# Projections of q and k as three float32r passes, and the splitting of the feed-forward weights as stages of its own

**Profile.** The page is one execution under the profiler, slowest core; times in us unless marked ns, Lnnn a source line. Parts: engine busy times, 40 slices in busy tenths (PEclk is TensorE's granted clock), DMA queues, the critical chain, the costliest instruction groups (busy, mean ns, idle before and its releaser), DMA issues.

```text
span 507.9 us, 9038 instructions
## 1 busy us (share of the span) xinstructions
PE 474.8 (93%) x3115; PEld 330.5 (65%) x3145; DVE 341.2 (67%) x786; ACT 221.2 (44%) x432; POOL 311.2 (61%) x357
## 2 busy tenths in 40 slices
PE   4546999999999999999999899999999999999996
PEld 3333677777767777677767677767576766576663
DVE  6649877787778877887787846576556556454322
ACT  1111555566556665566556564323232333232231
POOL 8746445456454666567464858677676768576443
PEclk9778999999999999999999889999999999999999
DMA  7155323122352323222330040403131314040401
GB/s 212 49 129 183 100 84 96 66 98 76 95 163 84 124 82 106 87 92 72 99 103 9 5 168 0 168 1 127 63 108 82 146 43 182 6 174 14 186 1 41
DMA packets 27605, 47.29 MB, mean 93 GB/s; under 512 B 4136, under 2 KB 22600, under 8 KB 26408
## 3 DMA queue, kind: packets, MB, share of 16 engines
q1 hardware_dynamic: 26696, 44.75, 26.3%
q10 hardware_dynamic: 864, 1.97, 1.3%
HBM read 35.16 MB, written 10.63 MB: 90 GB/s over the span
## 4 chain that ended last, share of the span: by engine, by line
PE 87%; DVE 6%; issue 2%; POOL 2%; DMA 1%; SPq 1%; ACT 1%; ACTq 0%; DVEq 0%; POOLq 0%
PE ps_b L1076 14%; PE ps_s L966 11%; PE ps_o L983 10%; PE ps_s L941 10%; PE ps_s L1045 7%; PE ps_s L1047 7%; PE ps_s L1046 7%; PE ps_s L939 5%; DVE neg_mx L741 2%; PE ps_t L1008 1%; PE ps_b L916 1%; PE ps_b L917 1%; PE ps_t L995 1%; PE ps_a L1024 1%; PE ps_a L916 1%
## 5 line engine op out<-in xcount | busy, mean ns | idle before, releaser
L734 DVE TENSOR_REDUCE mx<-ps_s 128x2 f32<-128x512 f32 (+1 forms) x192 | 127.0, 686 | 48.5 <-PE ps_s L941 45.4
L574 ACT ACTIVATE probs<-ps_s 128x512 f32<-128x512 f32 x192 | 110.9, 597 | 93.8 <-PE ps_s L966 93.4
L475 POOL TENSOR_SCALAR_AFFINE_SELECT probs<-probs 128x512 f32<-128x512 f32 (+1 forms) x96 | 75.2, 790 | 79.0 <-ACT probs L574 77.3
L517 POOL TENSOR_TENSOR v_ones<-v_ones,k_apart 128x512 f32<-128x512 f32 x64 | 82.5, 1290 | 59.7 <-DVE v_ones L865 58.8
L865 DVE TENSOR_TENSOR v_ones<-turned,ps_s 128x512 f32<-128x512 f32 x80 | 54.3, 685 | 71.2 <-PE ps_s L1047 44.7
L941 PE MATMUL ps_s<-k_apart,q_all 96*128 96x512 f32 x192 | 98.0, 523 | 0.6 <-DVE mx L734 0.4
L966 PE MATMUL ps_s<-q_all,k_apart 104*128 104x128 f32 (+1 forms) x512 | 88.4, 288 | 0.0
L966 PEld LDWEIGHTS ps_s<-q_all,k_apart 104*128 104x128 f32 x512 | 79.7, 194 | 9.5 <-ACT probs L574 1.7
L623 ACT ACTIVATE turned<-ps_s 128x512 f32<-128x512 f32 x80 | 47.8, 597 | 83.7 <-PE ps_s L1047 83.7
L1045 PE MATMUL ps_s<-h_hi,wgu_hi 128*128 128x512 f32 x160 | 81.0, 506 | 0.0
L1076 PE MATMUL ps_b<-v_ones,wd_sb 128*128 128x512 f32 x160 | 78.9, 599 | 0.0
(11 more groups left out here) (139 smaller groups left out, 601.9 us busy)
## 6 DMA issues: line engine op xcount, KB each, us to landing
k_apart<-comb_rows SPq DMA_DIRECT2D x8, 2048.0 KB, 7.2
qk_rows<-hilo SPq DMA_DIRECT2D x16, 512.0 KB, 2.6
q_all<-qk_rows SPq DMA_DIRECT2D x48, 128.0 KB, 2.8
k_apart<-qk_rows SPq DMA_DIRECT2D x192, 32.0 KB
out<-x_all SPq DMA_DIRECT2D x8, 256.0 KB, 2.4
gates<-gate_rows SPq DMA_DIRECT2D x1, 1024.0 KB, 6.0
q_all<-mT SPq DMA_DIRECT2D x64, 8.0 KB
xn<-in_wgu ACTq DMA_DIRECT2D x3, 256.0 KB, 2.7
```

The lines of the kernel that those rows point to most:

```text
L475: g.affine_select(out=v, in_=v, compare_op=ALU.is_ge, fill=0.0, base=0, pattern=[[0, NA if u < NG else 2 * NA], [1, P]], channel_multiplie ...
L517: g.tensor_tensor(h, h, w.rearrange("i (t e p) -> i e t p", t=T, e=E)[:, k - NSH], ALU.mult).then_inc(hid_weighed, 1)
L574: s.activation(probs[u][:, 512 * half:512 * half + 512], ps_s[2 + r % 2][:, :], ACT.Exp, scale=SCALE).then_inc(exp_done, 1)
L734: v.reduce_max(mx[:, 1 if heads == 2 else 0, NG * a + head:NG * a + head + heads], ps_s[r % 2][:, :].rearrange("p (g q) -> p g q", g=heads ...
```

**Old kernel.**

| | before |
|---|---|
| time, median of 3 runs (lowest to highest) | 509.97 us (507.98 to 512.22) |
| profiled execution: its own time / span in the profile | 509.68 us / 507.9 us |
| mean granted clock of TensorE, share of full speed | 0.972 |
| TensorE matmuls busy | 474.8 us, 93% of the span |
| VectorE busy | 341.2 us, 67% |
| GpSimd busy | 311.2 us, 61% |
| ScalarE busy | 221.2 us, 44% |
| chain that ended last: share of TensorE | 87% |
| chain: share of VectorE / waiting for nothing shown / GpSimd | 6% / 2% / 2% |

**Reference program.**

```python
def reference(x, Wq, Wk, Wv, Wo, gate_w, we_gate, we_up, we_down, ws_gate, ws_up, ws_down, c, wmod):
    mod = (silu(c) @ wmod).reshape(16, 6, 1, 128)
    sa, ca, ga, sb, cb, gb = (mod[:, n] for n in range(6))
    ga, gb = (sign(g) * maximum(abs(g), 0.25) for g in (ga, gb))
    h = layernorm(x) * (1 + ca) + sa                 # x: 16 x 256 x 128, float32
    Q, K = rope(heads(h @ Wq)), rope(heads(h @ Wk))  # 16 heads of 8
    attn = softmax(causal(Q @ K.T / sqrt(8)))
    x = x + ga * (merge(attn @ heads(h @ Wv)) @ Wo)
    h = layernorm(x) * (1 + cb) + sb
    comb = top-2 of 8 experts, softmax weights, kept while an expert's capacity (1280) lasts
    y = sum over experts e of comb[e] * ((silu(h @ we_gate[e].T) * (h @ we_up[e].T)) @ we_down[e].T)
    sh = (silu(h @ ws_gate.T) * (h @ ws_up.T)) @ ws_down.T     # two shared experts
    return x + gb * (y + sh)
```

**Patch.** The weights for q and k (plain and turned) and the block's h1 are each split into a float32r half hi, which is a copy, and lo, what hi leaves out. ScalarE makes hi and VectorE lo, once for the weights and once a block for h1. Each q or k product becomes three float32r passes: hi x hi, hi x lo, lo x hi. The projection of v still takes h1 in float32. The loads and splits of the feed-forward weights leave on_copy and x1 and become stages named w_load, w_high, w_low and load_down, with times of their own. The times of all other stages are new too; the periods are as before. The feed-forward table, left out here, changes in the same way.

```diff
--- before.py
+++ after.py
@@ -42,56 +42,60 @@
 
 ATTENTION_PERIOD, FEED_PERIOD = 16.0, 23.6
 ONCE = {
+    "act": """
+        w_load.0 -47.64, w_load.1 -21.59, w_high.0 9.54, w_load.2 25.64, w_high.1 45.13, w_high.2 52.65,
+        w_load.3 89.92, w_high.3 122.70, w_load.4 125.26, load_down 131.42, w_high.4 181.20""",
     "dve": """
-        gate_sizes 4.50""",
+        gate_sizes 1.68""",
     "pool": """
-        clear_v.2 -22.97, mask_rows -14.72, clear_v.0 11.52, ones_rows 11.86, clear_k.1 26.93,
-        clear_v.1 30.08, clear_v.3 54.54, clear_k.2 61.44, feed_constants 74.92""",
+        mask_rows -58.19, clear_k.1 7.01, ones_rows 15.92, clear_v.0 20.22, feed_constants 20.90,
+        w_low.0 22.68, clear_v.1 24.58, clear_v.2 33.97, clear_k.2 41.47, clear_v.3 47.35, w_low.1 88.93,
+        w_low.2 101.95, w_low.3 166.53, w_low.4 259.59""",
     "sp": """
-        put_gates -31.50, load_gates 29.38""",
+        put_gates -3.19, load_gates 52.47""",
 }
 
...
 ATTENTION = {
     "pe": """
-        x_turn 0.00, qk.0 1.84, qk.1 3.52, v 10.84, max.0 32.02, max.1 32.84, max.2 33.99, max.3 34.20,
-        max.4 35.00, max.5 37.89, max.6 38.02, max.7 39.80, max.8 40.82, max.9 41.57, max.10 44.09,
-        max.11 46.72, m_turn 49.51, exp.0 54.80, exp.1 55.38, exp.2 56.14, exp.3 57.47, exp.4 58.70,
-        exp.5 59.59, values.0 59.60, exp.6 62.88, exp.7 62.96, values.1 64.02, exp.8 64.81, exp.9 66.12,
-        values.2 66.95, exp.10 67.52, exp.11 68.14, values.3 69.21, values.4 71.71, values.5 72.52,
-        o_turn 74.58, on_turn 76.42, wo 79.94""",
+        x_turn 0.00, qk.0 12.16, qk.1 12.56, v 14.59, max.0 30.40, max.1 30.46, max.2 31.59, max.3 31.89,
+        max.4 33.83, max.5 34.88, max.6 36.17, max.7 37.44, max.8 40.43, max.9 40.63, max.10 41.09,
+        max.11 41.13, m_turn 45.14, exp.0 48.40, exp.1 50.11, exp.2 51.25, exp.3 52.65, exp.4 55.11,
+        values.0 55.30, exp.5 55.47, exp.6 56.50, values.1 56.91, exp.7 57.09, exp.8 58.53, exp.9 58.94,
+        exp.10 61.02, values.2 61.16, exp.11 61.47, values.3 61.90, values.4 62.82, values.5 63.61,
+        o_turn 66.91, on_turn 73.02, wo 74.54""",
     "act": """
-        h1 0.00, v_copy 12.23, hi 14.14, m_copy 48.20, aexp.0 52.59, aexp.1 53.37, aexp.2 55.68,
-        aexp.3 58.20, aexp.4 58.24, aexp.5 60.25, aexp.6 62.32, aexp.7 63.38, aexp.8 64.10, aexp.9 64.79,
-        aexp.10 65.05, aexp.11 66.20, o_copy 72.21, on_copy 78.02""",
+        h1 0.00, h1_high 3.04, hi 11.08, v_copy 14.02, m_copy 40.47, aexp.0 46.78, aexp.1 46.91,
+        aexp.2 48.29, aexp.3 49.54, aexp.4 50.30, aexp.5 52.93, aexp.6 53.06, aexp.7 53.93, aexp.8 54.76,
+        aexp.9 56.18, aexp.10 57.08, aexp.11 57.75, o_copy 62.16, on_copy 69.43""",
     "dve": """
-        stats 0.00, norm 11.91, rope.0 18.58, rope.1 22.61, dmax.0 48.37, dmax.1 48.91, dmax.2 48.91,
-        dmax.3 48.98, dmax.4 50.04, dmax.5 52.11, dmax.6 52.12, dmax.7 52.54, dmax.8 54.84, dmax.9 55.90,
-        dmax.10 60.54, dmax.11 61.86, neg 62.62, onorm 88.22, gated 94.33""",
+        stats 0.00, norm 2.30, h1_low 13.32, rope.0 16.84, rope.1 17.11, dmax.0 34.63, dmax.1 34.84,
+        dmax.2 35.23, dmax.3 36.78, dmax.4 37.82, dmax.5 37.85, dmax.6 41.60, dmax.7 41.77, dmax.8 42.72,
+        dmax.9 42.94, dmax.10 45.58, dmax.11 46.09, neg 46.13, onorm 74.54, gated 80.70""",
     "pool": """
-        rstd 0.00, add 21.52, lo 24.20, mask.0 66.57, mask.1 70.28, mask.2 73.12, mask.3 73.85,
-        mask.4 76.77, mask.5 77.90, x1 100.72""",
+        rstd 0.00, add 17.44, lo 19.45, mask.0 57.05, mask.1 58.96, mask.2 61.77, mask.3 62.73,
+        mask.4 63.91, mask.5 65.72, x1 90.40""",
     "sp": """
-        put 0.00, get_q 9.87, get_k 15.07, m_put 37.91""",
+        put 0.00, get_q 9.02, get_k 10.03, m_put 29.84""",
 }
...
+        wqk_hi = sb("wqk_hi", [P, 2, 2 * D], F32R)
+        wqk_lo = sb("wqk_lo", [P, 2, 2 * D], F32R)
+        h1_hi = sb("h1_hi", [P, S], F32R)
+        h1_lo = sb("h1_lo", [P, S], F32R)
...
                 pool.wait_ge(gated_ready, b + 1)
                 tiles = x_all[:, NT * b:NT * b + NT, :]
                 g.tensor_tensor(tiles, gated[:, :, :], tiles, ALU.add).then_inc(x1_ready, 1)
-                part = b - FIRST_SPLIT
-                if 0 <= part < PARTS:
-                    pool.wait_ge(w_hi_done, part + 1)
-                    g.tensor_tensor(wgu_lo[:, columns(part)], raw_part(part),
-                                    wgu_hi[:, columns(part)].bitcast(F32), ALU.subtract).then_inc(w_lo_done, 1)
+
+            def w_low(_, part):
+                pool.wait_ge(w_hi_done, part + 1)
+                g.tensor_tensor(wgu_lo[:, columns(part)], raw_part(part),
+                                wgu_hi[:, columns(part)].bitcast(F32), ALU.subtract).then_inc(w_lo_done, 1)
...
+            act.wait_ge(weights_loaded, 16 * 4)
+            s.activation(wqk_hi[:, 0, :], wqkv_sb[:, 0:2 * D], ACT.Copy).then_inc(wqk_hi_done, 1)
+            act.wait_ge(wturn_ready, 2)
+            s.activation(wqk_hi[:, 1, :], wturn_sb[:, :], ACT.Copy).then_inc(wqk_hi_done, 1)
+
             def modulated(dst, src, b, which):
                 return s.activation(dst, src, ACT.Identity, scale=mod[:, b, which:which + 1],
                                     bias=mod[:, b, which + 1:which + 2])
@@ -536,9 +551,15 @@
                     act.wait_ge(mod_stored, 1)
                 else:
                     act.wait_ge(v_ready, b)
-                    act.wait_ge(qk_ready, 2 * b)
+                    act.wait_ge(h1_lo_done, b)
                 act.wait_ge(xT1_ready, b + 1)
                 modulated(h1T[:, :], ps_a[:, 0:S], b, 0).then_inc(h1_copied, 1)
+
+            def h1_high(b):
+                act.wait_ge(h1_copied, b + 1)
+                if b > 0:
+                    act.wait_ge(qk_ready, 2 * b)
+                s.activation(h1_hi[:, :], h1T[:, :], ACT.Copy).then_inc(h1_hi_done, 1)
 
...
                 s.activation(onT[:, :], ps_t[:, 0:S], ACT.Copy).then_inc(on_copied, 1)
-                part = b - FIRST_SPLIT
-                if 0 <= part < PARTS:
-                    act.wait_ge(w_loaded[part % 2], 16 * (part // 2 + 1))
-                    s.activation(wgu_hi[:, columns(part)], raw_part(part), ACT.Copy).then_inc(w_hi_done, 1)
-                part += 1
-                if part == 0:
-                    s.dma_start(wd_sb[:, :], wd).then_inc(ffn_loaded, 16)
-                if 0 <= part < PARTS:
-                    if part >= 2:
-                        act.wait_ge(w_lo_done, part - 1)
-                    s.dma_start(raw_part(part), wgu[:, columns(part)]).then_inc(w_loaded[part % 2], 16)
+
+            def load_down(_):
+                s.dma_start(wd_sb[:, :], wd).then_inc(ffn_loaded, 16)
+
+            def w_load(_, part):
+                if part >= 2:
+                    act.wait_ge(w_lo_done, part - 1)
+                s.dma_start(raw_part(part), wgu[:, columns(part)]).then_inc(w_loaded[part % 2], 16)
+
+            def w_high(_, part):
+                act.wait_ge(w_loaded[part % 2], 16 * (part // 2 + 1))
+                s.activation(wgu_hi[:, columns(part)], raw_part(part), ACT.Copy).then_inc(w_hi_done, 1)
 
...
+            for j, raw in enumerate((wqkv_sb[:, 0:2 * D], wturn_sb[:, :])):
+                dve.wait_ge(wqk_hi_done, j + 1)
+                v.tensor_tensor(wqk_lo[:, j, :], raw, wqk_hi[:, j, :].bitcast(F32), ALU.subtract
+                                ).then_inc(wqk_lo_done, 1)
             dve.wait_ge(rope_ready, 1)
+
+            def h1_low(b):
+                dve.wait_ge(h1_hi_done, b + 1)
+                if b > 0:
+                    dve.wait_ge(qk_ready, 2 * b)
+                v.tensor_tensor(h1_lo[:, :], h1T[:, :], h1_hi[:, :].bitcast(F32), ALU.subtract).then_inc(h1_lo_done, 1)
 
...
+            def split_product(dst, w_hi, w_lo, x_hi, x_lo):
+
+                mm(dst, w_hi, x_hi, start=True, stop=False)
+                mm(dst, w_hi, x_lo, start=False, stop=False)
+                return mm(dst, w_lo, x_hi, start=False, stop=True)
+
+            def gu_product(bank, i, c0):
+                return split_product(bank[:, :], wgu_hi[:, c0:c0 + I], wgu_lo[:, c0:c0 + I],
+                                     h2_hi[i % 2][:, :], h2_lo[i % 2][:, :])
+
             def qk_project(b, j):
                 bank = (ps_b, ps_a)[j]
-                pe.wait_ge(h1_copied, b + 1)
+                pe.wait_ge(h1_lo_done, b + 1)
                 if b == 0:
-                    pe.wait_ge(weights_loaded, 16 * 4)
-                    pe.wait_ge(wturn_ready, 2)
+                    pe.wait_ge(wqk_lo_done, 2)
                 elif j == 0:
                     pe.wait_ge(v_copied, 2 * b)
-                mm(bank[:, 0:S], wqkv_sb[:, D * j:D * j + D], h1T[:, :], start=True, stop=True)
-                mm(bank[:, S:2 * S], wturn_sb[:, D * j:D * j + D], h1T[:, :], start=True, stop=True
-                   ).then_inc(qk_ready, 1)
+                for o in range(2):
```

(37 more changed lines are left out.)

**Forecast.** The prediction took TensorE to bound the kernel where the change acts. From 510.0 us it took 4.5 for the passes, added 2 for the start and took 2 for sooner pipeline filling: 505.5 us, range 500.5 to 510.

**Outcome.** New time over old: 0.9951, so close to no change.

| | before | after |
|---|---|---|
| time, median of 20 runs each (lowest to highest) | 510.30 us (506.06 to 512.64) | 507.88 us (506.39 to 509.46) |
| ratio after to before | | 0.9951, 95% interval 0.993 to 0.9972 |
| profiled execution: its own time / span | 509.68 / 507.9 us | 508.60 / 506.5 us |
| mean granted clock of TensorE | 0.972 | 0.988 |
| TensorE matmuls busy | 474.8 us | 466.6 us |

The kernel is 2.4 us faster, about 0.5%, which is clear of the noise. Of all executions in this document one was in a slow state, 765.7 us at a mean granted clock of 0.564 (the passes in the old order), and the ratios leave it out. TensorE is busy for 8.2 us less, but the span is only 1.4 us shorter: the rest has turned into idle time of TensorE.

The account below looks back on a forecast made before the run.

Parts of the forecast that it names:

- Passes: q and k projections: three float32r passes take 0.36 us, 0.07 less than a float32 product; 64 x 0.07 = 4.5 us saved.
- what a projection costs TensorE counts in full: Between 60 and 120 us TensorE is busy for all 60.00 us, so projection time saved there shortens the kernel fully.
- VectorE's spare time covers the added halves of h1: Between 60 and 120 us VectorE has 14 us to spare, so the added halves of h1 should cost nothing.
- The start: Before the first projection: halves come first, h1_low waits behind gate_sizes; first projection near 17.5 us, first rope about 2 us later.
- The new order of attention: Pipeline fill: a block's exponentials come about 6 us earlier behind its start, the pipeline fills sooner, giving back 2 us.
- The splits of the feed-forward weights: Moving these splits only moves work of idle engines and is worth nothing by itself.
- The other side: Late first rope delays every later load, TensorE waits in blocks where it never waited; costs 7 us, ends at 512.5 us.

**Why the prediction was right in its range and wrong in its sum.**

The change made the kernel 2.4 us faster, 510.30 to 507.88 us (ratio 0.9951, 0.993 to 0.9972). The prediction was 505.5 us, a range of 500.5 to 510 and within 1% as the likeliest outcome, so time and direction fit. The sum behind it did not: it put 4.5 us on the passes and nothing on what gave the gain.

**The main cause of the measured gain is a tie in the old feed-forward timetable that the new one doesn't have.** In the old one the last down product of a pair of blocks stood level with a gate-and-up product of the next pair; where rounding put it behind that, the transposition of the pair's result followed directly. The kernel before with only the time of this down product moved from 336.79 to 336.70 took 507.01 us against 510.69, 3.7 us less (1.9 to 4.8 by the interval of the ratio). Three pairs of blocks lose a 0.93 us wait of TensorE for ScalarE's copy and the stall around it, 1.1 us a pair (24.56 us in place of 25.65 in two, 23.23 in place of 24.32 in one). The kernel after has the same 24.55 us a pair; from its first to its last gate-and-up product it takes 192.0 us in place of 195.6. The prediction read no row of the feed-forward part and had no term for the new times of those stages. A smaller gain lies at the end of attention, 1.6 us, where the old order ran at a granted clock of 0.50 from 290 to 295 us and the new one at 1.00; the prediction had no term for that either. That the time fell into the range is therefore in part luck.

**Passes: 64 products x 0.07 us = 4.5 us saved.** This is the term that was mis-sized. The price of a pass was right (0.12 us apart) and TensorE is freed for 0.30 us a block, but of this only 0.07 us a block comes out: the period is 16.23 us with the passes and 16.30 us with float32 projections in the same order, 0.7 us over the ten steady blocks. The step that failed is that what a projection costs TensorE counts in full, because TensorE was busy for all of 60 us. That it was busy did not mean that the others had time to spare at the right moment. When TensorE came round 0.30 us sooner, the second instruction of VectorE's norm found no gap between GpSimd's addition and its masking. The norm's two instructions took 2.34 us in place of 1.55, and the row maxima held TensorE for 0.21 us. With that masking left out, the period was 16.00 us with the passes and 16.30 with float32, so the loss is shown to lie there. The port pair as an exclusive lock, which the Trainium skill tells in "SBUF — State Buffer", section "SBUF: two separate sides", fits this too: the second instruction ended 0.08 us behind the masking. That VectorE's spare time covers the added halves of h1 did hold in these blocks; it failed at the start.

**The start: 2 us lost.** The direction was right and the size too small. The first rope came 3.4 us late. The prediction saw that the low half of the first h1 stands behind the gate computations on VectorE. It missed that the clearing of a key buffer had moved to the head on GpSimd, where its 3.58 us stretched four copies of VectorE from 0.98 to 4.71 us. With this clearing and the gate computations moved back the kernel took 505.46 us, 2.4 us less than the kernel after (2.1 by the ratios to before), and so the late start does reach the end. The halves have a part of their own in it: with float32 projections in the new order the first max scores came at 34.3 us in place of 36.7. So what the steady part gives is lost at the start, and the whole kernel with float32 projections in the new order took 507.31 us (median) against 507.88. Beside it on the same chip, the kernel after with only the transposition of a pair's result due earlier took 507.19. As it stands, the passes bring nothing that these runs can show.

**The new order of attention: 2 us given back.** The exponentials did start sooner, at 52.5 us in place of 55.4. In the same executions the first block's maxima were transposed 2.2 us sooner, but the third block's 2.5 us later. The new order's own period with float32, 16.30 us, is also longer than the 15.95 us of the old one where no weights are split. TensorE has no gap in either, and why the same products take 0.35 us more a block stays open. So no gain of the order shows in attention's first blocks or its steady part. But the passes need some new order: put into the old one, with the low half of h1 ahead of the negated maxima, they took 537.98 us, as VectorE stood idle for 1.7 to 2.4 us a block there and the clock fell to 0.50 in two blocks.

**The splits of the feed-forward weights: worth nothing by themselves.** True of the total, 510.61 against 510.69 us with that alone, but not because they filled idle engines: they had stretched blocks by up to 0.49 us each, 2.7 us together, and in the profiled execution the moved loads and the moved splitting took 3.5 us at the start.

**The other side: the late rope and waits in blocks that never waited, 7 us.** Both came, in small: the third block's maxima 2.5 us later, and 4.2 us of idle time between 60 and 120 us. It didn't show in the total because the feed-forward part and the end of attention gave more.

**What to carry to other kernels.**

Before a change of arithmetic is credited with a time, run the new schedule with the old arithmetic: here that took as long as the whole change, and one edited tie in the old schedule gave all of it. When work is ordered by sorting computed times, look for ties: three of seven rounds went the slow way by rounding alone. On a stretch where TensorE is always busy, a saved 0.30 us counts only if the engine that feeds it can be 0.30 us earlier too, so look at the order of instructions in one period and not at the busy shares.

**What the runs showed of the hardware.**

- A clearing of 128x4096 on GpSimd (3.5 us) held small VectorE instructions between SBUF tiles for as long as it ran: four copies of 128x128 took 4.71 us in place of 0.98, and a TENSOR_SCALAR of 128x16 took 3.88 us in place of 0.17. It did not hold all: in the kernel before, VectorE's product of a PSUM bank with the rope table took its usual 0.69 us at 23.84, while the same clearing ran (21.84 to 25.35).
- VectorE's norm (a TENSOR_SCALAR from SBUF to SBUF) got in where GpSimd left 0.24 us between two long instructions, and did not where it left none: 1.55 us against 2.34 us for the norm's two instructions.
- Three float32r passes of 256 columns followed each other every 0.12 us in the steady part and every 0.21 us in the first block, where the two float32 instructions of one product had taken 0.85 us together against 0.43 later. So a split product was 0.64 us against 0.85 at the start and 0.36 against 0.43 later. The granted clock is 1.00 in both places (11 to 15 us before, 19 to 22 us after), so it does not account for the slow pace at the start, whose cause stays open.
- TensorE's granted clock fell to 0.50 behind a wait in some kernels and not in others. In the kernel before, TensorE was busy for 0.73 us from 286 to 288 us and the clock was 0.50 from 290 to 294; in the kernel after, it was busy for 1.40 and 1.43 us in the two stretches of 2 us from 292 to 296 and the clock stayed at 1.00.
